# Making the first layer norm of six blocks on a transposed copy of x

## The chip, the cores and the metric

The kernel runs on one core of a Trainium2 chip. The time is the device time of one execution in microseconds (us); the lower the better. The engines are TensorE (PE), VectorE (DVE), ScalarE (ACT) and GpSimd (POOL); SyncE (SP) issues most DMAs, in the order of its queue. Each engine runs its own list of instructions in order, and semaphores order them between the engines.

## The reference

Two decoder-like layers over x of 2 x 1024 x 256 with a context of 2 x 64 x 192:

```python
x = x + L0_xattn(layernorm(x), ctx)    # 16 heads, softmax; then relu(out @ W1 + b1) @ W2 + b2
x = x + L0_ffn(layernorm(x))           # 8 experts, top 2, rank-16 LoRA on a shared wi (1024), relu, wo
x = x + L1_xattn(layernorm(x), ctx)    # one head, softmax
x = x + L1_ffn(layernorm(x))           # linear, plus pooled @ disha

def _layernorm(x, axis=-1, eps=1e-05):
    m = jnp.mean(x, axis=axis, keepdims=True)
    v = jnp.var(x, axis=axis, keepdims=True)
    return (x - m) / jnp.sqrt(v + eps)
```

The change is in the first of the four norms. Everything is float32.

## The kernel before

The 2048 tokens are cut into 8 blocks (NBLK) of 256 tokens (T), each two tiles of 128 (NT = 2); the 256 features are two chunks of 128 (KC = 2). A product in float32 is made of three fast passes: each operand is split into a high part (suffix _h, a rounding by ScalarE) and a low part (suffix _l, the rest, by VectorE or GpSimd), and `three` multiplies high by high, low by high and high by low.

The order of the work is written out by hand, once per engine, in a function `body(a, f, c, h)`. It holds four blocks at different stages: h is in its first norm and its queries, a in the first attention, f in the feed-forward layer with the experts, c in the second layer. Body i has a = i, f = i - 1, c = i - 2 and h = i + 1 where these exist; bodies 0 to 7 run one after the other, then `drain` and `end`. "Body 3" below is the one with h = 4.

A norm j runs in these steps, each on its engine. VectorE: `norm_stats` (mean and variance; negated mean nm, variance plus eps ve). GpSimd: `scale` (rs = ve to the power -1/2; nmr = nm times rs). ScalarE: `normalise` (xn = x * rs + nmr, one instruction per tile, with token on the partition). TensorE: `transposes` (four 128x128 transposes of xn into a bank of PSUM, so that the feature is on the partition). ScalarE: `high` copies the bank to xta_h (for the first norm), VectorE: `low` makes xta_l. `a_queries(h)` multiplies them with the query weights. Norm 1 has the tiles xin, xn1, xta; norms 2, 3 and 4 the same with xmid/xtf, x2/xtc and x3/xtd.

Names used further: at_h and at_l are the two parts of the masked low-rank activations of block f; `f_first` multiplies them (128x256 matmuls, at_* by lb_*), `c_scores` multiplies xtc by g (128x64 matmuls) and stands ahead of it. `weights_shift` and `weights_exp` are the softmax of those scores (sc). oa_h and oa_l are the parts of the attention's output; `attended_low` (GpSimd) makes oa_l, and `a_hidden` (TensorE) needs it. `gated` (GpSimd) makes xg in two operations, `sum_low` makes hid_l, `hidden_low` makes hs_l, `residual` makes xr from xin. SP's queue holds, for each block, the load of x (xin) and twelve small copies of the queries into the tile stack (`stack_q`).

## Time and profile before

| | us |
|---|---|
| median of 3 runs | 365.21 (364.08 to 367.74) |
| the profiled execution's own time | 364.53 |
| its span, first to last instruction | 362.6 |
| one body in the steady part (from GpSimd's last norm factor of one body to that of the next) | 37.70 |

The span is what the trace shows; the execution's own time has 1.9 us more around it. Times with a point in the text, such as 147.93, are us from the span's start. In a timeline row the bracket at the end says how long the engine sat idle before the row and which result ended that. PE is TensorE's matmuls and PEld its weight loads, which run beside them. Matmuls are pipelined: the next one starts before the last one's printed end, so what a group takes of TensorE's time is the distance between the starts.

### The profile page before, as it was taken

Reading aid. Unit: us, or ns where it says so; the run is one execution under the profiler, and the core shown is the slowest. Engines: PE = TensorE matmul, PEld = TensorE weight load, DVE = VectorE, ACT = ScalarE, POOL = GpSimd, SP = SyncE. Lnnn points to the kernel's source line nnn. Section 1 sums busy time; section 2 is a strip of 40 time slices with the busy share of each in tenths; the row PEclk is TensorE's granted clock in tenths of the full one; section 3 lists DMA queues with packets and bytes.
Section 4 is the critical chain, followed back from the end, with each engine's and each line's share of the span. In section 5 each row is a group of like instructions: output and inputs, shape, how many; then the busy total and the mean of one; then the engine's idle time right before and its main releaser. Section 6 shows DMA issues by size and latency. Waiting matters only on the chain.

```text
span 362.6 us, 6594 instructions
## 1 busy us (share of the span) xinstructions
PE 320.7 (88%) x2565; PEld 292.8 (81%) x2565; DVE 237.6 (66%) x646; ACT 182.5 (50%) x358; POOL 146.9 (41%) x163
## 2 busy tenths in 40 slices
PE   3636896999999999999999999999999997998584
PEld 2524896899979997999898989998899887997573
DVE  3856388635886578667766876767676682656464
ACT  3246734671667355745665465555573646244110
POOL 1914570654065406460447133722563246134301
PEclk9968899899999999999999999999999999999955
DMA  7679130004000310031003100220011000000000
GB/s 248 171 227 360 53 81 2 0 5 112 2 3 7 97 45 0 2 90 48 13 0 71 46 31 2 62 57 29 2 44 45 32 0 3 0 31 0 2 29 29
DMA packets 14238, 18.85 MB, mean 52 GB/s; under 512 B 2144, under 2 KB 10464, under 8 KB 13952
## 3 DMA queue, kind: packets, MB, share of 16 engines
q1 hardware_dynamic: 12336, 15.12, 14.9%
q10 hardware_dynamic: 1872, 3.31, 2.6%
q8 instruction: 20, 0.33, 0.4%
q14 instruction: 10, 0.08, 0.1%
HBM read 9.51 MB, written 2.62 MB: 33 GB/s over the span
## 4 chain that ended last, share of the span: by engine, by line
PE 73%; ACT 12%; DVE 8%; DMA 2%; SPq 1%; issue 1%; POOL 1%
PE psI L281 24%; PE psI L421 10%; PE psP L281 9%; PE psT L281 6%; PE psS L281 5%; PE psT L296 4%; ACT hs L727 3%; ACT hs_h L732 3%; PE psP L362 3%; PE psS L325 2%; PE psP L363 2%; PE psS L348 2%; PE psP L534 2%; ACT r L747 2%; ACT qu_h L706 1%
## 5 line engine op out<-in xcount | busy, mean ns | idle before, releaser
L1280 POOL TENSOR_TENSOR rs<-ve,mhalf 128x2 f32<-128x2 f32 x30 | 21.4, 712 | 112.9 <-DVE ve L927 112.9
L1297 POOL TENSOR_TENSOR hid_l<-r,hid_h 128x512 fp32r<-128x512 f32 x32 | 40.7, 1286 | 18.9 <-ACT hid_h L752 18.9
L747 ACT ACTIVATE r<-psI,first 128x256 f32<-128x256 f32 x60 | 25.0, 472 | 34.9 <-PE psI L421 34.9
L421 PE MATMUL psI<-at_h,lb_h 128*128 128x256 f32 x120 | 36.6, 305 | 4.3 <-DVE at_l L998 3.0
L421 PE MATMUL psI<-at_h,lb_l 128*128 128x256 f32 x120 | 34.5, 287 | 0.0
L421 PE MATMUL psI<-at_l,lb_h 128*128 128x256 f32 x120 | 34.3, 286 | 0.0
L1291 POOL TENSOR_TENSOR hs_l<-hs,hs_h 128x512 fp32r<-128x512 f32 x16 | 20.5, 1282 | 31.5 <-ACT hs_h L732 30.6
L1006 DVE SCALAR_TENSOR_TENSOR r<-psI,nbi,r 128x256 f32<-128x256 f32 x60 | 25.6, 476 | 11.7 <-PE psI L421 11.6
L947 DVE RECIPROCAL rec<-psP 128x256 f32<-128x256 f32 x16 | 28.0, 1753 | 7.4 <-PE psP L363 7.4
L421 PEld LDWEIGHTS psI<-at_h,lb_h 128*128 128x128 f32 x120 | 23.3, 194 | 8.6 <-DVE wc_l L1199 3.2
L281 PE MATMUL psI<-xtf_h,wi_h 128*128 128x256 f32 x120 | 24.5, 286 | 0.0
L281 PE MATMUL psI<-xtf_l,wi_h 128*128 128x256 f32 x120 | 24.0, 282 | 0.0
L281 PE MATMUL psI<-xtf_h,wi_l 128*128 128x256 f32 x120 | 23.9, 281 | 0.0
L711 ACT ACTIVATE stack<-psP 16x2048 fp32r<-16x2048 f32 x8 | 14.9, 1867 | 17.2 <-PE psP L333 17.2
L421 PEld LDWEIGHTS psI<-at_h,lb_l 128*128 128x128 f32 x120 | 23.4, 195 | 0.0
L421 PEld LDWEIGHTS psI<-at_l,lb_h 128*128 128x128 f32 x120 | 23.3, 194 | 0.0
L943 DVE TENSOR_REDUCE mx<-psS 128x16 f32<-128x1024 f32 x15 | 18.3, 1217 | 7.6 <-PE psS L325 7.6
L716 ACT ACTIVATE ex<-psS 128x512 f32<-128x512 f32 x32 | 18.3, 602 | 9.1 <-PE psS L348 9.1
L752 ACT ACTIVATE hid_h<-r 128x512 fp32r<-128x512 f32 x32 | 19.9, 629 | 5.2 <-DVE r L1006 5.1
L696 ACT ACTIVATE xn<-x,nmr,rs 128x256 f32<-128x256 f32 x28 | 15.3, 594 | 12.1 <-POOL nmr L1282 11.4
L296 PE MATMUL psT<-first,xn 128*128 128x128 f32 x120 | 18.9, 279 | 1.8 <-ACT xn L696 1.8
L696 ACT ACTIVATE xn<-xmid,nmr,rs 128x256 f32<-128x256 f32 x16 | 8.8, 595 | 21.8 <-POOL nmr L1282 21.8
(258 smaller groups left out, 931.4 us busy)
## 6 DMA issues: line engine op xcount, KB each, us to landing
stack<-qu_h SPq DMA_DIRECT2D x60, 64.0 KB, 2.1
xin<-in_x SPq DMA_DIRECT2D x8, 256.0 KB, 2.8
stack<-qu_l SPq DMA_DIRECT2D x32, 64.0 KB, 2.0
out<-x ACTq DMA_DIRECT2D x7, 256.0 KB, 2.0
raw_wi<-in_wi SPq DMA_DIRECT2D x1, 1024.0 KB, 7.1
raw_wo<-in_wo SPq DMA_DIRECT2D x1, 1024.0 KB, 10.5
kv<-in_kv SPq DMA_DIRECT2D x2, 384.0 KB, 9.7
raw_w<-in_w ACTq DMA_DIRECT2D x1, 512.0 KB, 7.8
```

The source lines that it names most:

```text
L281: last = mm(out, lhs(a, c), rhs(b, c), start=start and q == 0 and k == 0, stop=stop and q == 2 and k == n - 1, **kw)
L296: last = nc.tensor.transpose(bank[:, c * T + t * P:c * T + (t + 1) * P], XN[j][:, t, c * P:(c + 1) * P], ident)
L421: last = mm(bank[:, k * T:(k + 1) * T], (WH, WL)[x]["lb"][:, 0, f * P:(f + 1) * P], AT[y][:, which, :], start=False, stop=q == 2, skip_gro ...
L696: A(XN[j][:, t, :], src[:, t, :], ACT.Identity, scale=lnst[j][4][:, t:t + 1], bias=lnst[j][5][:, t:t + 1]).then_inc(S(f"ln{j}_xh"), 1)
L716: A(EX[:, 2 * d:2 * d + 2, :], S_(d % 2).rearrange("p (k n) -> p k n", k=2), ACT.Exp, scale=SCALE).then_inc(S("ex"), 1)
L747: last = A(R1[:, f, :], bank[:, k * T:(k + 1) * T], ACT.Relu, bias=cols[:, BI + f:BI + f + 1])
L752: A(HH[:, 2 * u:2 * u + 2, :], R1[:, 2 * u:2 * u + 2, :], ACT.Identity).then_inc(S("hidh"), 1)
L947: V.reciprocal(REC[:, m, :], P_(m)[:, T:2 * T]).then_inc(S("rec"), 1)
L1006: last = V.scalar_tensor_tensor(out=R1[:, f, :], in0=bank[:, k * T:(k + 1) * T], scalar=nbi[:, f:f + 1], in1=R1[:, f, :], op0=MAX, op1=ADD)
L1280: G_.tensor_tensor(rs[:, :], ve[:, :], mhalf[:, :], ALU.pow).then_inc(S(f"ln{j}_rs"), 1)
L1291: G_.tensor_tensor(HS[1][:, two, :], HS32[:, two, :], as32(HS[0][:, two, :]), ALU.subtract).then_inc(S("hsl"), 1)
L1297: G_.tensor_tensor(HL[:, two, :], R1[:, two, :], as32(HH[:, two, :]), ALU.subtract).then_inc(S("hidl"), 1)
```

## The change

For h of 2 and more (the third block and those behind it; BY_PE = 2) the first norm no longer goes through a normalised xn1 and transposes. The host gives x a second time, transposed (xt, one 128x512 tile per block, feature on the partition). The statistics still come from xin with the token on the partition, so the two factors of each token (rs and nmr, now side by side in the 128x4 tile moments) have to get from one value per partition to one value per column: SP writes the tile to DRAM (2 KB) and reads these 2 KB back into every partition (across, 128x512). GpSimd multiplies and adds (`across_norm`, in place in xn1), ScalarE's `across_high` and VectorE's subtraction split the result from SBUF.

Moved with it: `norm_stats(1, h)` of VectorE from the middle of body h - 1 to the end of body h - 2; one `sum_low` of GpSimd behind `attended_low`; the load of x in SP's queue from ahead of a block's `load_across` to behind the last block's query copies, which is the same place among the other transfers; TensorE's wait for x3 from the first norm's transposes to the second norm's.

SP:

```diff
-                    sp.wait_ge(S("ln1_xh"), b * NT)
+                    sp.wait_ge(S("ln1_xh") if b <= BY_PE else S("ln1_st"), b * NT)
                     sp.wait_ge(S("xres"), b)
                 sp.dma_start(XIN, x_v[b]).then_inc(S("x_in"), 16)
+
+            def load_across(b):
+
+                if b == BY_PE:
+                    sp.wait_ge(S("ln1_T"), b)
+                sp.wait_ge(S("ln1_l"), b)
+                sp.dma_start(xn1[:, :], io["xt"][b * P:(b + 1) * P, :]).then_inc(S("xt_in"), 16)
+                sp.wait_ge(S("ln1_nmr"), b + 1)
+                sp.dma_start(dr_mom.rearrange("(p q) -> p q", p=P), moments[:, :]).then_inc(S("mom_out"), 16)
+                sp.wait_ge(S("mom_out"), (b - BY_PE + 1) * 16)
+                sp.dma_start(across[:, :], dr_mom.unsqueeze(0).broadcast_to([P, 2 * T])).then_inc(S("mom_in"), 16)
...
             for b in range(1, NBLK):
-                if b > 1:
-                    load_x(b)
+                if b >= BY_PE:
+                    load_across(b)
                 stack_q(b, 0)
                 stack_q(b, 2)
                 stack_q(b, 1)
+                if b + 1 < NBLK:
+                    load_x(b + 1)
```

TensorE, in `body`:

```diff
                     f_first(f, 3)
-                if H_:
-                    if C_:
-                        pe.wait_ge(S("x3"), (c + 1) * NT)
+                if H_ and h < BY_PE:
                     transposes(1, h, T_(1))
...
                     values1()
                 if A_:
+                    if C_:
+                        pe.wait_ge(S("x3"), (c + 1) * NT)
                     transposes(2, a, T_(1))
```

ScalarE (the calls of `normalise` and `high` are kept for h below BY_PE) and VectorE, in `body`:

```diff
+            def across_high(b):
+                act.wait_ge(S("xt_n"), b - BY_PE + 1)
+                A(XTA[0], XT, ACT.Identity).then_inc(S("ln1_h"), 1)
...
                     high(1, h, XTA, T_(1))
+                elif H_:
+                    across_high(h)
...
                     low(1, h, XTA, T_(1))
+                elif H_:
+                    dve.wait_ge(S("ln1_h"), h + 1)
+                    V.tensor_tensor(XTA[1], XT, as32(XTA[0]), SUB).then_inc(S("ln1_l"), 1)
...
                     low(3, f, XTC, T_(0))
+                if a + 2 < NBLK:
+                    dve.wait_ge(S("x_in"), (a + 3) * 16)
+                    norm_stats(1, a + 2, XIN)
```

GpSimd:

```diff
+            def across_norm(b):
+
+                four = across[:, :].rearrange("p (n q t) -> p q t n", n=P, q=2)
+                row = lambda q: four[:, q].unsqueeze(1).broadcast_to([P, KC, NT, P])
+                parts = XT.rearrange("p c (t n) -> p c t n", t=NT)
+                pool.wait_ge(S("xt_in"), (b - BY_PE + 1) * 16)
+                pool.wait_ge(S("mom_in"), (b - BY_PE + 1) * 16)
+                G_.tensor_tensor(parts, parts, row(0), ALU.mult).then_inc(S("xt_s"), 1)
+                pool.wait_ge(S("xt_s"), b - BY_PE + 1)
+                G_.tensor_tensor(parts, parts, row(1), ALU.add).then_inc(S("xt_n"), 1)
...
                     gated(f)
+                if H_ and h >= BY_PE:
+                    across_norm(h)
+                if F_:
                     sum_low(f, 0)
-                    sum_low(f, 1)
                 if a == 0:
                     low_weights("w2", 0, 1)
                 if A_:
                     attended_low(a, 0)
                     attended_low(a, 1)
+                if F_:
+                    sum_low(f, 1)
```

What this does to the order of the instructions, at three places. VectorE, from the last result of body 2 (xtc_l) into body 3, before:

```order
L931 TENSOR_TENSOR xtc_l<-psT,xtc_h 128x512
L998 TENSOR_TENSOR at_l<-psT,at_h 128x512
L1019 TENSOR_TENSOR sc<-psT,gb 128x128
L1022 TENSOR_REDUCE mx<-sc 128x2
L1024 TENSOR_TENSOR sc<-sc,mx 128x128
L919 BN_STATS st<-xin 128x6 x2
L924 BN_AGGR mv<-st 128x2 x2
L926 TENSOR_SCALAR nm<-mv 128x2
L927 TENSOR_SCALAR ve<-mv 128x2
L1029 TENSOR_REDUCE sum<-sc 128x2
```

and now:

```order
L957 TENSOR_TENSOR xtc_l<-psT,xtc_h 128x512
L945 BN_STATS st<-xin 128x6 x2
L950 BN_AGGR mv<-st 128x2 x2
L952 TENSOR_SCALAR nm<-mv 128x2
L953 TENSOR_SCALAR ve<-mv 128x2
L1024 TENSOR_TENSOR at_l<-psT,at_h 128x512
L1045 TENSOR_TENSOR sc<-psT,gb 128x128
L1048 TENSOR_REDUCE mx<-sc 128x2
L1050 TENSOR_TENSOR sc<-sc,mx 128x128
```

The statistics of the first norm (st, mv, nm, ve of xin) stood behind the small scores' shift (sc) and now stand between xtc_l and at_l.

GpSimd in body 3, from the first norm's factors to oa_l, before:

```order
L1280 TENSOR_TENSOR rs<-ve,mhalf 128x2
L1282 TENSOR_TENSOR nmr<-nm,rs 128x2
L1303 TENSOR_TENSOR xg<-crow,gate 128x512
L1307 TENSOR_TENSOR xg<-xg,xmid 128x512
L1297 TENSOR_TENSOR hid_l<-r_49,hid_h 128x512 x2
L1286 TENSOR_TENSOR oa_l<-o,oa_h 128x256 x2
L1291 TENSOR_TENSOR hs_l<-hs_58,hs_h 128x512 x2
```

and now:

```order
L1312 TENSOR_TENSOR moments<-ve,mhalf 128x2
L1314 TENSOR_TENSOR moments<-nm,moments 128x2
L1346 TENSOR_TENSOR xg<-crow,gate 128x512
L1350 TENSOR_TENSOR xg<-xg,xmid 128x512
L1323 TENSOR_TENSOR xn<-xn,across 128x512
L1325 TENSOR_TENSOR xn<-xn,across 128x512
L1340 TENSOR_TENSOR hid_l<-r_49,hid_h 128x512
L1329 TENSOR_TENSOR oa_l<-o,oa_h 128x256 x2
L1340 TENSOR_TENSOR hid_l<-r_49,hid_h 128x512
L1334 TENSOR_TENSOR hs_l<-hs_58,hs_h 128x512 x2
```

Two operations over xn and across stand ahead of the first hid_l, and the second hid_l is behind oa_l.

TensorE in body 3, from `f_first` to `a_hidden`, before:

```order
L421 MATMUL psI<-at_h,lb_h 128x256
L421 MATMUL psI<-at_h,lb_l 128x256
L421 MATMUL psI<-at_l,lb_h 128x256
L296 MATMUL psT<-first,xn 128x128 x4
L281 MATMUL psS<-oa_h,w_h 128x256 x2
L281 MATMUL psS<-oa_h,w_l 128x256 x2
L281 MATMUL psS<-oa_l,w_h 128x256 x2
```

and now:

```order
L441 MATMUL psI<-at_h,lb_h 128x256
L441 MATMUL psI<-at_h,lb_l 128x256
L441 MATMUL psI<-at_l,lb_h 128x256
L301 MATMUL psS<-oa_h,w_h 128x256 x2
L301 MATMUL psS<-oa_h,w_l 128x256 x2
L301 MATMUL psS<-oa_l,w_h 128x256 x2
```

The four transposes of xn are gone, and `a_hidden` follows `f_first` directly.

## Rows read from the trace of the kernel before

**Rows 1.** The page: the span, and TensorE's busy time, share and count.

```profile
span 362.6 us, 6594 instructions
...
PE 320.7 (88%) x2565; PEld 292.8 (81%) x2565; DVE 237.6 (66%) x646; ACT 182.5 (50%) x358; POOL 146.9 (41%) x163
```

**Rows 2.** Busy time by engine in one steady body: us, PE, PEld, DVE, ACT, POOL, PEclk.

```profile
129.25:166.95 37.70, 36.76 (x316) 34.12 (x315) 27.14 (x77) 21.52 (x44) 16.02 (x19) 1.00 0.14 36
```

**Rows 3.** Waits of TensorE over the span: total us, times, longest.

```profile
PE psT L281 <- DVE xtc_l L931: 2.7, 6, 0.5
```

**Rows 4.** Timeline of TensorE where body 3 begins: start us, us, instruction.

```profile
134.60 0.41 PE L281 MATMUL psT<-g_h,xtc_h 128*128 128x64 f32 x2 [0.51 <-DVE xtc_l L931]
...
135.73 0.39 PE L281 MATMUL psT<-g_l,xtc_h 128*128 128x64 f32 x2
135.96 0.36 PE L421 MATMUL psI<-at_h,lb_h 128*128 128x256 f32 x1
```

**Rows 5.** Timeline of VectorE over the same border.

```profile
133.85 0.69 DVE L931 TENSOR_TENSOR xtc_l<-psT,xtc_h 128x512 fp32r<-128x512 f32 x1 [0.59 <-ACT xtc_h L701]
134.46 0.68 DVE L998 TENSOR_TENSOR at_l<-psT,at_h 128x512 fp32r<-128x512 f32 x1
...
137.02 0.75 DVE L919 BATCH_NORM_STATS2 st<-xin 128x6 f32<-128x256 f32 x2
...
138.16 0.16 DVE L927 TENSOR_SCALAR ve<-mv 128x2 f32<-128x2 f32 x1
138.23 0.28 DVE L1029 TENSOR_REDUCE sum<-sc 128x2 f32<-128x128 f32 x1
```

**Rows 6.** Timeline of TensorE at the transposes of the first norm, body 3.

```profile
147.93 0.60 PE L296 MATMUL psT<-first,xn 128*128 128x128 f32 x4
148.28 0.48 PE L281 MATMUL psS<-oa_h,w_h 128*128 128x256 f32 x2
148.60 0.40 PE L281 MATMUL psS<-oa_h,w_l 128*128 128x256 f32 x2
...
151.24 0.40 PE L281 MATMUL psP<-xta_h,wq_h 128*128 128x256 f32 x2
```

**Rows 7.** Timeline of GpSimd in body 3.

```profile
138.40 0.69 POOL L1280 TENSOR_TENSOR rs<-ve,mhalf 128x2 f32<-128x2 f32 x1 [8.18 <-DVE ve L927]
139.17 0.20 POOL L1282 TENSOR_TENSOR nmr<-nm,rs 128x2 f32<-128x2 f32 x1
139.32 1.04 POOL L1303 TENSOR_TENSOR xg<-crow,gate 128x512 f32<-128x512 f32 x1
...
141.74 1.28 POOL L1297 TENSOR_TENSOR hid_l<-r,hid_h 128x512 fp32r<-128x512 f32 x1
...
146.50 1.43 POOL L1286 TENSOR_TENSOR oa_l<-o,oa_h 128x256 fp32r<-128x256 f32 x2 [1.66 <-ACT oa_h L721]
```

**Rows 8.** Timeline of ScalarE in body 3.

```profile
146.69 0.42 ACT L721 ACTIVATE oa_h<-o 128x256 fp32r<-128x256 f32 x1 [0.27 <-DVE o L949]
...
148.86 0.60 ACT L701 ACTIVATE xta_h<-psT 128x512 fp32r<-128x512 f32 x1
```

**Rows 9.** DMA issues: queue, count, KB each, median us from issue to landing.

```profile
xin<-in_x SPq DMA_DIRECT2D x8, 256.0 KB, 2.8
...
out<-x ACTq DMA_DIRECT2D x7, 256.0 KB, 2.0
...
ks<-dr_kdh SPq DMA_DIRECT2D x2, 256.0 KB, 4.0
...
dr_kdh<-kd_h SPq DMA_DIRECT2D x1, 256.0 KB, 2.5
```

**Rows 10.** Timeline of TensorE where body 1 begins.

```profile
62.01 0.49 PE L421 MATMUL psI<-at_h,lb_h 128*128 128x256 f32 x1 [3.02 <-DVE at_l L998]
```

**Rows 11.** Timeline of GpSimd and VectorE in body 0, at the same moment.

```profile
47.87 1.27 POOL L1314 TENSOR_TENSOR xr<-xin,kept 128x512 f32<-128x512 f32 x1
47.91 1.52 DVE L1199 TENSOR_TENSOR ga_l<-raw_ga,ga_h 128x272 fp32r<-128x272 f32 x1
```

More of the change, by code:

```diff
@@ L31 @@
 SROWS = 3 * PW + HEADS
+BY_PE = 2
 EPS = 1e-5
@@ L158, in build @@
     lnst = {j: (sb(f"st{j}", [P, NT * 6]), sb(f"mv{j}", [P, NT * 2]), sb(f"ve{j}", [P, NT]), sb(f"nm{j}", [P, NT]),
-                sb(f"rs{j}", [P, NT]), sb(f"nmr{j}", [P, NT])) for j in (1, 2, 3, 4)}
+                sb(f"rs{j}", [P, NT]), sb(f"nmr{j}", [P, NT])) for j in (2, 3, 4)}
+    moments = sb("moments", [P, 2 * NT])
+    lnst[1] = (*(sb(n, [P, NT * w]) for n, w in (("st1", 6), ("mv1", 2), ("ve1", 1), ("nm1", 1))),
+               moments[:, 0:NT], moments[:, NT:2 * NT])
+    across = sb("across", [P, 2 * T])
+    XT = r3(xn1, KC)
     lg, srt, srtd, srte = (sb(n, [P, NT * EXPERTS]) for n in ("lg", "srt", "srtd", "srte"))
@@ L830, in body @@
                     high_weights("w2")
-                if H_:
+                if H_ and h < BY_PE:
                     normalise(1, h, XIN)
@@ L840, in body @@
                     first_relu(f, 3)
-                if H_:
+                if H_ and h < BY_PE:
                     high(1, h, XTA, T_(1))
+                elif H_:
+                    across_high(h)
                 if a == 0:
@@ L1135, in body @@
                     weights_shift(c)
-                if H_:
+                if H_ and h < BY_PE:
                     dve.wait_ge(S("x_in"), (h + 1) * 16)
@@ L1150, in body @@
                     attended(a, 1)
-                if H_:
+                if H_ and h < BY_PE:
                     low(1, h, XTA, T_(1))
+                elif H_:
+                    dve.wait_ge(S("ln1_h"), h + 1)
+                    V.tensor_tensor(XTA[1], XT, as32(XTA[0]), SUB).then_inc(S("ln1_l"), 1)
                 if a == 0:
@@ L1393, in _ @@
             end(NBLK - 1)
-IN = ["x", "a1", "first", "kept", "wq", "kv0", "vrows", "kv1", "passing", "w1", "w2", "ga", "lb", "late", "wi", "wo",
+IN = ["x", "xt", "a1", "first", "kept", "wq", "kv0", "vrows", "kv1", "passing", "w1", "w2", "ga", "lb", "late", "wi", "wo",
       "wc"]
```

2 lines of the change are left out of this document (added).

## Prediction

> **What bounds the kernel now.** I read the page first: TensorE is busy 320.7 of 362.6 us, the other engines far less [rows 1]. Then the table of busy time by stretch: in a steady body TensorE works 36.76 of 37.70 us, at full clock [rows 2]; VectorE has 10.6 us free there, ScalarE 16.2, GpSimd 21.7. Then TensorE's waits: the one that comes back in six bodies is 0.5 us for xtc_l, VectorE's last result of the body before [rows 3, 4]. So an instruction taken from TensorE is worth its issue time, and a result that TensorE waits for, or would wait for with less than about 0.5 us of cover, is on the path too. I then went along the timelines of one body (body 3: a = 3, f = 2, c = 1, h = 4) at the two places where the change puts something ahead of such a result.
>
> **What goes from TensorE.** Four transposes in each of bodies 1 to 6. The group starts at 147.93 and the next matmul at 148.28 [rows 6], so it takes 0.35 us. But the matmuls behind it (a_hidden) need oa_l, and GpSimd ends its second oa_l at 146.50 + 1.43 = 147.93 [rows 7]: today the transposes cover that handoff. A result reaches a waiting TensorE some 0.06 us after its end (xtc_l ends at 133.85 + 0.69 = 134.54, the matmul starts at 134.60 [rows 4, 5]). So a_hidden starts at about 147.99 and not at 147.93: **0.29 us gained per body, 1.7 us in six.** This uses ends of GpSimd, which are rough; the bounds are 0.2 and 0.4. The first norm's two ScalarE normalisations leave as well; ScalarE is not on the path, so they are worth nothing. Its split xta_h stays where it stood, behind the last relu (148.86 [rows 8]), and xta_l behind it is not later than now.
>
> **What VectorE's statistics cost in their new place.** They took 138.23 - 137.02 = 1.21 us of VectorE's time [rows 5], behind the low part at_l and the scores' shift, in a stretch where no one was late. Now they stand between xtc_l and at_l. at_l started at 134.46 and will start at 135.67, ending at 135.67 + 0.68 = 136.35; TensorE reaches its first matmul with at_l, the one at 135.96, after twelve small matmuls that need xtc_l only [rows 4], so it waits until 136.35 + 0.06 = 136.41. **0.45 us lost per body, in bodies 2 to 6: 2.25 us.** What follows (first relu, second factor) hangs on those matmuls and moves along; the shift and the exponential of the small scores move by about 0.1 us and have the 0.45 us as cover. In body 1 there is no xtc_l and TensorE already waits 3.02 us for at_l [rows 10], so the statistics come on top in full: **1.21 us.** Body 7 has none. The wait for x at the new place costs nothing: the load of x stays where it was in SP's queue, behind the query copies, and lands 2.8 us after its issue [rows 9], several microseconds before the end of the body. The wait for x3 moves to a later place of TensorE, where x3 is long there.
>
> **What GpSimd and the DMA add: a new chain with a deadline.** Two operations over 128x512 stand ahead of attended_low, and they wait for two DMAs in a row. With all times at body 3's old clock:
> statistics end at 134.46 + (138.32 - 137.02) = 135.76, where 138.32 is 138.16 + 0.16 [rows 5]; both factors end 1.05 us later (138.32 to 139.37 now [rows 5, 7]), at 136.81. SP is idle then: its last work, the load of the transposed x, needs only xta_l of the block before, so it landed long ago. The write of the factors: 2.0 us as a 256 KB store, 2.5 as the other store to DRAM [rows 9]; no row has packets of 16 bytes; I take 2.0, the row of the stores in the steady part, since the amount is small. The read of 2 KB into each partition: 2.8 us as x, 4.0 as the keys' read back, which ran in the crowded start [rows 9]; the steady one is nearer, 2.8. That gives 141.7 with 0.1 for handoffs, and gated is done by then (it takes 141.74 - 139.32 = 2.42 us [rows 7], so it ends at 139.2).
> The two operations: the trace has 1.28 us for two contiguous operands and 1.04 where one of them repeats a single element [rows 7], so fetching one operand is worth 0.24 us. The factors lie 16 bytes apart, which no row shows. Bounds: 1.04, and 2.56 (as if double the elements went through). I take one more fetch, 1.28 + 0.24 = 1.52 us, 3.1 us for both with their handoff. Then hid_l, 1.28. Sum: 141.7 + 3.1 + 1.3 = 146.1. attended_low starts today at 146.50, after ScalarE's oa_h, and all of that moves with TensorE by 0.45, to 146.95. **0.8 us to spare: no cost.** In body 1 TensorE is 1.2 us later and not 0.45, so more is to spare. The second hid_l, now behind attended_low, ends at 147.93 + 0.45 + 1.28 = 149.7, and GpSimd's next work needs what a_hidden makes only then: free.
> The Trainium skill, page "GPSIMD Engine Reference", section "Performance pitfalls for Q7 kernels", speaks against this layout: a read whose step is over 8 bytes costs about half as much again per element. By that rule each operation would be 1.28 x 1.5 = 1.92 us, the sum 146.9 and the spare nearly nothing; no row of the trace shows it.
>
> **Two-operand collisions.** A 272-wide subtraction of VectorE with both operands in SBUF took 1.52 us while GpSimd ran a 1.27 us operation, where a 512-wide one with one operand in PSUM takes 0.68 [rows 5, 11]: it was held until GpSimd had finished. The changed xta_l reads two SBUF operands. It wants to start when xta_h ends, 148.86 + 0.60 + 0.45 = 149.9 [rows 8], and GpSimd's moved hid_l is over at about 149.7; the first matmul that needs the split follows at 151.24 + 0.45 - 0.29 = 151.4 [rows 6]. The last step of the scores' shift (two SBUF operands as well) now meets gated and may be held by up to 1.04 us [rows 7]; what waits for it is an exponential that stands in ScalarE's queue behind the first relu, and that comes 0.45 us later too. Nothing in the sum for both, 0.2 us a body at worst.
>
> **Sum.** -1.7 + 2.25 + 1.2 = +1.8 us on the profiled execution's own 364.5: 366.3. The median of the three runs is 0.7 above that execution, so the median moves to about 367.0; between the two I say 366.6. The work taken from TensorE is real, but the statistics are moved onto a path with less cover than they are long.
>
> **Rivals.**
> (1) The new chain on GpSimd is late (slower). Place: attended_low of bodies 2 to 6, which a_hidden waits for. Price: every 0.1 us of the chain over its 0.8 us to spare costs 0.5 us in five bodies. One bad bound is enough to bring it in: a read of 4.0 us gives 0.4 late, operations at 2.56 us each 1.3 late, all three bounds together 0.5 + 1.2 + 2.1 - 0.8 = 3.0 late, 15 us. It decides (slower by over 1%, 3.7 us) from (3.7 - 1.8) / 5 = 0.4 us late. For it: three durations that the trace doesn't show in this form stand in a row. Against: none of them needs to be at its bound, and the DMA queues are nearly empty then (share 0.14 [rows 2]). A typical case, 0.9 us late: 366.6 + 4.5 = 371.1.
> The rule of the Trainium skill on wide steps, named above, would by itself only use up the 0.8 us.
> (2) The statistics cost bodies 2 to 6 nothing, because TensorE's queue there has more cover than I read. Then only body 1 pays: -1.7 + 1.2 = -0.5, 364.7. For it: the row shows no wait for at_l in those bodies today. Against: at_l ends at 135.14 and is wanted at 135.96, 0.8 us of cover against 1.21.
> (3) Faster by over 1%: six times 0.35 us is 2.1, and more than 3.7 is wanted. It needs that taking ScalarE's normalisation and the transposes away also ends other waits, and 0.94 us per body is all that TensorE idles [rows 2].
> (4) The change doesn't do what it says: the order of instructions shows 24 transposes fewer and the moved statistics, so no.
>
> **How the numbers follow.** Forecast, chain in time: 0.52. Rival (1): 0.30, of it 0.23 past the 1% mark. Rival (2): 0.14. Rival (3): 0.04. A measurement of this kernel can tell about 1%, 3.7 us, from no change. Faster 0.04, slower 0.23, and same 0.73. The range reaches down to rival (2) and a little under it for the spread of the runs (the lowest of before is 1.1 below the median), 364.2, and up to rival (1)'s typical case, 371.0; the corner of all bounds stays outside.
>
> **What would show it.** In the changed profile: the body's length 37.70 becomes about 37.86 in bodies 2 to 6. A wait of TensorE for at_l of 0.4 to 0.5 us in those bodies and of about 4.2 in body 1; statistics right behind xtc_l. The write of the factors near 2.0 us, the broadcast near 2.8, the two operations near 1.5 each, and no GpSimd idle ended by oa_h turned into a wait of TensorE for oa_l above 0.1. If TensorE waits for oa_l by 0.4 us and more, rival (1) holds; if it never waits for at_l, rival (2). I would be wrong altogether if the broadcast read, 128 reads of the same 2 KB, were slowed by that: nothing here shows such a read.

## The result, and the profile after

The changed kernel takes **370.97 us** (median of 4 executions, 370.74 to 371.66); the kernel before took 365.21 (364.08 to 367.74). The ratio is 1.0117, with a 95% interval of 1.0064 to 1.0169: slower by about 1.2%. The two medians alone are 1.6% apart; over which executions the ratio is formed is not known here. The profiled execution took 370.95 us with a span of 369.1 (before: 364.53 and 362.6), so the two spans, 6.5 us apart, show the difference that the times show. (A ratio leaves out executions more than 1.5% above the fastest of the same kernel; a median given beside it is over all of them, so the two can differ a little.)

The page answers to [rows 1]: span, busy time, share and count.

```profile
span 369.1 us, 6572 instructions
...
PE 322.3 (87%) x2541; PEld 293.3 (79%) x2541; DVE 243.0 (66%) x646; ACT 177.2 (48%) x346; POOL 165.7 (45%) x175
```

TensorE has 24 matmuls fewer and ScalarE 12 instructions fewer, as foreseen; GpSimd has 12 more and 18.8 us more work. TensorE's busy time rose all the same, by 1.6 us. Busy time stretches when the clock is low (in body 3 the matmuls with at_l start 0.21 us apart for a while, and 0.12 us apart otherwise), so that is a first hint at the clock.

To see where 6.5 us went I cut both spans at the same instruction, the first transpose of the low-rank activations (psT<-first,am) of TensorE in each body. In body 3 of the kernel before it starts at 133.02, 1.58 us ahead of the first row of [rows 4]. The table of stretches of the changed kernel: start and end, length, then busy time of PE, PEld, DVE, ACT, POOL, the granted clock (1.00 is 2.4 GHz, 0.50 is 1.2 GHz), DMA share and GB/s. Bodies 5 and 6 (37.92 and 37.94) read like body 4.

```profile
60.34:99.00 38.66, 34.07 (x274) 31.38 (x275) 23.37 (x65) 18.68 (x37) 18.39 (x19) 0.96 0.18 42
99.00:136.87 37.87, 36.84 (x309) 33.87 (x310) 28.05 (x79) 20.60 (x41) 19.13 (x21) 1.00 0.17 43
136.87:175.83 38.96, 37.95 (x311) 35.31 (x310) 27.58 (x77) 20.70 (x41) 19.15 (x21) 0.96 0.18 48
175.83:213.74 37.91, 36.68 (x311) 33.80 (x310) 27.58 (x77) 20.59 (x41) 19.14 (x21) 1.00 0.19 50
...
289.60:327.80 38.20, 35.24 (x294) 32.96 (x293) 21.47 (x66) 17.32 (x37) 13.95 (x16) 0.96 0.02 8
327.80:369.10 41.30, 28.97 (x201) 26.21 (x199) 21.34 (x66) 11.07 (x27) 10.62 (x12) 0.84 0.06 20
```

The same of the kernel before (body 3 is 37.70, bodies 4 to 6 are 37.70, 37.70 and 37.73, as in [rows 2]):

```profile
57.86:95.61 37.75, 34.40 (x278) 31.79 (x278) 23.34 (x65) 19.61 (x39) 15.35 (x17) 0.95 0.12 29
95.61:133.02 37.41, 36.82 (x313) 34.18 (x314) 27.45 (x79) 21.54 (x43) 16.02 (x19) 1.00 0.11 29
...
283.85:320.57 36.72, 33.77 (x293) 31.47 (x292) 21.46 (x66) 17.32 (x37) 13.96 (x16) 1.00 0.03 9
320.57:362.60 42.03, 29.75 (x201) 26.99 (x199) 21.50 (x66) 11.05 (x27) 10.61 (x12) 0.80 0.05 19
```

What lies ahead of the first mark is the start: 60.34 against 57.86. So, after minus before: start +2.48, body 1 +0.91, body 2 +0.46, body 3 +1.26, bodies 4, 5 and 6 +0.21, +0.22 and +0.21, body 7 +1.48, the tail (what follows body 7) −0.73. The bodies that the change touches (1 to 6) give 3.27 us; 3.23 us lie where the change does nothing that the sum had counted. Body 7 differs by its clock, 0.96 against 1.00, with the same work in it.

TensorE's waits over the span (total, times, longest), which answer to [rows 3]:

```profile
PE psI L441 <- DVE at_l L1024: 5.6, 6, 4.2
...
PE psP L301 <- DVE xta_l L957: 4.7, 1, 4.7
...
PE psT L301 <- DVE xtc_l L957: 2.7, 6, 0.5
PE psS L301 <- POOL oa_l L1329: 2.6, 2, 2.5
```

The wait for xtc_l is what it was. New are five short waits for at_l beside the long one of body 1, which grew from 3.02 [rows 10] to 4.2. The wait for xta_l is at the start and grew from 1.5 to 4.7. Of the two for oa_l, 2.5 was there before; 0.15 is new, in body 2.

Body 4 begins at 175.83. TensorE there, answering to [rows 4] and, in the last row, to [rows 6]:

```profile
177.41 0.41 PE L301 MATMUL psT<-g_h,xtc_h 128*128 128x64 f32 x2 [0.51 <-DVE xtc_l L957]
...
179.22 0.39 PE L441 MATMUL psI<-at_h,lb_h 128*128 128x256 f32 x1 [0.28 <-DVE at_l L1024]
...
191.25 0.50 PE L301 MATMUL psS<-oa_h,w_h 128*128 128x256 f32 x2
```

From the first low-rank matmul with xtc_l to the first that comes with at_l it was 134.60 to 135.96, 1.36 us; it is now 177.41 to 179.22, 1.81 us: 0.45 more. (The printed idle time is 0.28 only, since the ends of pipelined matmuls are modelled; starts are the safer reading.) From that matmul to the first with oa_h it was 12.32 us [rows 4, 6] and is 12.03: 0.29 less. Both are the sizes that the sum had.

VectorE over the border into body 3 shows why, beside [rows 5]: the statistics stand between xtc_l and at_l.

```profile
137.71 0.69 DVE L957 TENSOR_TENSOR xtc_l<-psT,xtc_h 128x512 fp32r<-128x512 f32 x1 [0.59 <-ACT xtc_h L721]
138.31 0.74 DVE L945 BATCH_NORM_STATS2 st<-xin 128x6 f32<-128x256 f32 x2
...
139.45 0.16 DVE L953 TENSOR_SCALAR ve<-mv 128x2 f32<-128x2 f32 x1
139.52 0.68 DVE L1024 TENSOR_TENSOR at_l<-psT,at_h 128x512 fp32r<-128x512 f32 x1
```

GpSimd in body 4, beside [rows 7]:

```profile
178.65 0.69 POOL L1312 TENSOR_TENSOR moments<-ve,mhalf 128x2 f32<-128x2 f32 x1 [5.61 <-DVE ve L953]
...
185.19 1.56 POOL L1323 TENSOR_TENSOR xn<-xn,across 128x512 f32<-128x512 f32 x1 [3.15 <-DMA across<-dr_mom]
186.83 1.54 POOL L1325 TENSOR_TENSOR xn<-xn,across 128x512 f32<-128x512 f32 x1
188.33 1.29 POOL L1340 TENSOR_TENSOR hid_l<-r,hid_h 128x512 fp32r<-128x512 f32 x1
189.76 1.43 POOL L1329 TENSOR_TENSOR oa_l<-o,oa_h 128x256 fp32r<-128x256 f32 x2
```

The new operations take 1.56 and 1.54 us, hid_l ends at 189.62, and oa_l starts at 189.76, 10.54 us behind the first at_l matmul. Before it started 146.50 − 135.96 = 10.54 behind it. So the chain is in time, but hardly 0.1 us is left of it. The DMA issues (count, KB, median us from issue to landing), which answer to [rows 9], show where the spare went:

```profile
across<-dr_mom SPq DMA_DIRECT2D x6, 256.0 KB, 3.7
...
kept<-in_kept SPq DMA_DIRECT2D x1, 212.0 KB, 6.4
...
dr_mom<-moments SPq DMA_DIRECT2D x6, 2.0 KB, 1.8
```

The write takes 1.8 and the broadcast read 3.7, where the prediction put 2.0 and 2.8. The last reading is the clock of TensorE in body 3, in windows of 2 us behind the two short waits:

```profile
140.00:142.00 2.00, 1.74 (x9) 1.74 (x10) 1.73 (x4) 0.35 (x1) 1.78 (x4) 0.66 0.07 9
142.00:144.00 2.00, 2.00 (x12) 2.00 (x11) 0.45 (x2) 1.53 (x5) 1.08 (x1) 0.50 0.01 0
144.00:146.00 2.00, 2.00 (x26) 1.52 (x25) 1.35 (x4) 1.08 (x3) 0.00 (x0) 0.98 0.44 91
```

For about 3.4 us TensorE ran at the lower of its two levels. Bodies 4 to 6 have the same two waits and no such dip (1.00 throughout); body 3 is 1.05 us longer than they are. In the kernel before the first of the two waits is there alone [rows 3, 4], and its bodies 2 to 6 have no dip.

That leaves three questions for the chip: is the loss in bodies 1 to 6 the moved statistics alone; is the dip in body 3 part of the change; and does the change delay the start?

### The profile page after: what moved, and what is told of

It reads as the page before. It is cut to its first block, busy times and chain, and to the rows that moved or that the text cites. A ratio compares the mean times of both kernels' runs of the same rounds, so it can differ in the third digit from the quotient of the medians.

```text
span 369.1 us, 6572 instructions
## 1 busy us (share of the span) xinstructions
PE 322.3 (87%) x2541; PEld 293.3 (79%) x2541; DVE 243.0 (66%) x646; ACT 177.2 (48%) x346; POOL 165.7 (45%) x175
## 4 chain that ended last, share of the span: by engine, by line
PE 67%; DVE 12%; ACT 11%; DMA 4%; POOL 3%; issue 1%; SPq 1%; POOLq 0%
PE psI L301 23%; PE psP L301 10%; PE psI L441 10%; PE psS L301 5%; PE psT L301 3%; ACT hs L751 3%; PE psT L316 3%; ACT hs_h L756 2%; PE psS L345 2%; PE psP L382 2%; PE psS L368 2%; PE psP L383 2%; PE psP L554 2%; ACT qu_h L730 1%; DVE kd_h L1235 1%
## 5 line engine op out<-in xcount | busy, mean ns | idle before, releaser
L1312 POOL TENSOR_TENSOR rs<-ve,mhalf 128x2 f32<-128x2 f32 x22 | 15.3, 698 | 55.3 <-DVE ve L953 55.3
L441 PE MATMUL psI<-at_l,lb_h 128*128 128x256 f32 x120 | 35.1, 292 | 0.0
L1312 POOL TENSOR_TENSOR moments<-ve,mhalf 128x2 f32<-128x2 f32 x8 | 6.1, 767 | 49.0 <-DVE ve L953 49.0
```

The source lines that it names most:

```text
L441: last = mm(bank[:, k * T:(k + 1) * T], (WH, WL)[x]["lb"][:, 0, f * P:(f + 1) * P], AT[y][:, which, :], start=False, stop=q == 2, skip_gro ...
L1312: G_.tensor_tensor(rs[:, :], ve[:, :], mhalf[:, :], ALU.pow).then_inc(S(f"ln{j}_rs"), 1)
```

## The experiments

Medians of the kernel before differ between chips (365.2 to 369.1), so ratios to the kernel before on the same chip are compared, and profiled executions body by body.

### The changed kernel again

No edit: the same file, to see how much of it repeats.

> The changed kernel once more, unaltered, for what varies from one execution to the next. The profiled execution of the changed kernel lost 2.5 us before body 1 (the first low-rank transposes at 60.34 and not 57.86), because GpSimd's 5.4 us operation on ks began at 9.56 and not 10.40 and held VectorE's kd_h. Theory A (chance: it depends on when the DMA of kept lands): some executions start body 1 at about 57.9 and the times spread by 2 to 3 us. Theory B (the change itself does it): every execution starts body 1 near 60.3 and the ratio stays at 1.012 to 1.017.

Measured: 371.55 us (370.77 to 372.53, 6 executions) against 366.44 (363.04 to 369.96, 17 executions); ratio 1.0164 (1.0115 to 1.0213). Bodies 38.69, 37.68, 38.99, 37.91, 37.91, 37.95, 38.22, the start 61.60. So it repeats, dip in body 3 and long start included. All ten executions of the changed kernel lie within 2 us, at 370.7 or more, while the kernel before spreads over 7 us. The ratio and the profiled start fit theory B; a start near 57.9, as theory A had it, was not seen.

### The start: GpSimd's block of constants

In the start VectorE's kd_h reads two operands in SBUF, and GpSimd fills `ks` with one operation over 16x2048. VectorE and then GpSimd in the changed kernel:

```profile
8.22 5.25 DVE L1235 TENSOR_TENSOR kd_h<-kt_h,first 128x256 fp32r<-128x256 f32 x2
13.40 0.68 DVE L957 TENSOR_TENSOR xta_l<-psT,xta_h 128x512 fp32r<-128x512 f32 x1
```

```profile
9.56 5.37 POOL L1426 TENSOR_SCALAR ks<-first 16x2048 fp32r<-16x2048 f32 x1 [0.17 <-POOL xr L1357]
```

And in the kernel before:

```profile
8.06 0.75 DVE L1203 TENSOR_TENSOR kd_h<-kt_h,first 128x256 fp32r<-128x256 f32 x2
10.00 0.69 DVE L931 TENSOR_TENSOR xta_l<-psT,xta_h 128x512 fp32r<-128x512 f32 x1 [1.19 <-ACT xta_h L701]
10.61 4.51 DVE L1251 TENSOR_TENSOR kb<-kt_h,first 128x1024 fp32r<-128x1024 f32 x1
```

```profile
10.40 5.37 POOL L1379 TENSOR_SCALAR ks<-first 16x2048 fp32r<-16x2048 f32 x1 [0.17 <-POOL xr L1314]
```

In the kernel before kd_h slips in ahead of the 5.37 us operation and takes 0.75; only kb, which also reads two SBUF operands, is held (4.51). In the changed kernel xr was done earlier, so `ks` starts at 9.56, and kd_h, which starts at 8.22 behind GpSimd's xr, is held by both for 5.25 us; xta_l, which TensorE waits for, stands behind it. The Trainium skill, page "SBUF — State Buffer", section "Who interferes with whom", says that a VectorE instruction with two SBUF inputs contends with a GpSimd instruction that reads SBUF; these rows agree (0.75 against 5.25 us for the same instructions). kd_h ends at 13.47, 1.46 us ahead of the printed end of `ks`, 14.93 (spans of GpSimd are rough). Which of them comes first goes with when the load `kept` lands, which GpSimd's xr waits for: 7.3 us after its issue before, 6.4 after. To take the collision out of both kernels I moved GpSimd's operation behind what VectorE has to do.

In the kernel before:

```
-            G_.tensor_scalar(ks[3 * PW:SROWS, :].rearrange("p (b h k) -> p b h k", b=BATCH, h=HEADS),
...
             last.then_inc(S("kb1"), 1)
+            pool.wait_ge(S("kd_l"), KC)
+            pool.wait_ge(S("kb1"), 1)
+            G_.tensor_scalar(ks[3 * PW:SROWS, :].rearrange("p (b h k) -> p b h k", b=BATCH, h=HEADS),
...
```

> The kernel before with one thing changed: GpSimd's 5.4 us operation on ks stands behind VectorE's kd_l and GpSimd's kb, so that it can't hold kd_h, xta_l or kb of VectorE. If that collision sets the start: kb of VectorE takes 1.2 us and not 4.5, TensorE's wait of 1.5 us for it goes, body 1 starts 1 to 3 us earlier and the time is 362 to 364 us. If the start is bound by the transfers of the query stack anyway: 365.

Measured: 365.42 (363.16 to 367.66, 12 executions); ratio 0.9989 (0.9952 to 1.0026). kb took 1.70 instead of 4.51 and TensorE's wait for it was gone, yet the start was 57.70 against 57.86. The two starts did not run at the same clock (the kernel before, then this version):

```profile
0.00:57.86 57.86, 38.91 (x233) 31.85 (x233) 35.27 (x72) 26.92 (x41) 26.80 (x23) 0.91 0.58 179
```

```profile
0.00:57.70 57.70, 42.17 (x232) 34.85 (x232) 33.67 (x72) 26.88 (x41) 27.39 (x23) 0.88 0.61 179
```

So some of what the edit gave may have gone to the clock, and that the wait for kb only covered other work is not shown. In the time no gain is seen; the interval leaves room for one of 0.5%.

The same edit in the changed kernel:

> The changed kernel with the same one thing changed. Theory A: against e2, which has the same start, only the bodies differ: +0.9 us in body 1, +0.2 in each of bodies 2 to 6 and what TensorE's clock takes, 1.9 to 4 us in all, so 365 to 367 us and a ratio to e2 of 1.005 to 1.011. Theory B: the difference to e2 stays at 5.8 us or more.

Measured: 368.85 (368.54 to 371.45, 6 executions); ratio 1.0104 (1.0049 to 1.0159). kd_h took 2.13 and the start was 58.57. Against the kernel of the experiment ahead, on the same chip, it is 3.4 us longer by the medians and 3.0 by the spans: start +0.87, body 1 +0.82, body 2 +0.34, body 3 +1.27, bodies 4 to 6 +0.20, +0.21, +0.14, body 7 0.0, the tail −0.8. Body 7 is 38.2 in both. So with the start put right, the change costs 3.0 us in bodies 1 to 6, about the same as in the first comparison (3.27), and 2.7 us of the changed kernel's time (371.55 − 368.85) were the start.

The opposite, the collision forced on the kernel before: `ks` ahead of xr.

```
             scale(1, 0)
-            pool.wait_ge(S("ld_kept"), 16)
-            residual(0)
             pool.wait_ge(S("ld_first"), 16)
...
             G_.tensor_scalar(ks[3 * PW:SROWS, :].rearrange("p (b h k) -> p b h k", b=BATCH, h=HEADS),
...
             pool.wait_ge(S("ks_ind"), 1)
+            pool.wait_ge(S("ld_kept"), 16)
+            residual(0)
```

> The kernel before with GpSimd's operation on ks ahead of xr, which makes it begin at about 7.5 in every execution, before VectorE's kd_h. If the collision costs what the changed kernel's start suggests: VectorE's kd_h takes 5 us, body 1 starts near 60.3 or later and the time is 367 to 369 us. If the start of the changed kernel was late for another reason: within 0.7 us of before.

Measured: 369.28 (368.29 to 370.41, 6 executions); ratio 1.0105 (1.0055 to 1.0155). kd_h took 3.81, the start was 60.62, bodies 2 to 6 stayed at 37.4 to 37.8. That is 3.9 us over its version with `ks` late (369.28 − 365.42), of which the profiled starts show 2.9 us (60.62 − 57.70). The edit also puts xr behind `ks`, so it is near to the collision of the changed kernel and not the same.

Does the change bring it on? The changed kernel has one input more (the transposed x), which could shift the loads. The kernel before with that input added and never read:

```
-IN = ["x", "a1", "first", "kept", "wq", "kv0", "vrows", "kv1", "passing", "w1", "w2", "ga", "lb", "late", "wi", "wo",
+IN = ["x", "xt", "a1", "first", "kept", "wq", "kv0", "vrows", "kv1", "passing", "w1", "w2", "ga", "lb", "late", "wi", "wo",
...
         "x": np.asarray(x).reshape(BATCH * SEQ, D),
+        "xt": np.asarray(x).reshape(NBLK, P, NT, KC, P).transpose(0, 4, 3, 2, 1).reshape(NBLK * P, KC * T),
```

> The kernel before with the transposed x only added to its inputs, read by no one. In the three profiles with that input the DMA of kept landed 5.2 to 6.4 us after its issue, in the three without it 6.6 to 7.3; with the earlier landing GpSimd's ks operation gets ahead of VectorE's kd_h. Theory C (where the inputs lie in DRAM decides it): kept lands in about 6 us, kd_h takes about 5 us, body 1 starts near 60.3 and the time is 2 to 3 us over before. Theory D (chance, or something else in the changed kernel): like before, within 1 us.

Measured: 367.80 (365.25 to 370.74, 10 executions) against 367.42; ratio 0.9999 (0.9961 to 1.0037). `kept` landed after 6.0 us and kd_h took 4.53, as theory C had it, but the time did not move from that of the kernel before on the same chip. The start of the profiled execution was 58.47 only, at a higher clock, 0.94:

```profile
0.00:58.47 58.47, 39.25 (x233) 31.91 (x233) 37.73 (x72) 26.74 (x41) 26.52 (x23) 0.94 0.57 177
```

The unread input does not make the time longer.

And the kernel before as it is, once more, to see whether the collision comes by itself:

> The kernel before once more, unaltered, for a second profile of its start. In its first profile kept landed after 7.3 us and kd_h escaped GpSimd's ks operation. If the landing varies from one execution to the next: another landing time, and if it is under about 6.5 us kd_h takes some 5 us and body 1 starts 2 us later for the same clock. If it is fixed without the transposed input: 6.9 to 7.3 us and kd_h 0.75. The bodies come out at 37.7 again.

Measured: 368.79 (366.38 to 370.06, 8 executions) against 369.13 (19 executions); ratio 0.9999 (0.9962 to 1.0037). In its profiled execution `kept` landed after 5.6 us, the start was 60.16, the span 366.7, with body 7 at 38.18. VectorE, then GpSimd:

```profile
8.62 4.22 DVE L1203 TENSOR_TENSOR kd_h<-kt_h,first 128x256 fp32r<-128x256 f32 x2
12.77 0.68 DVE L931 TENSOR_TENSOR xta_l<-psT,xta_h 128x512 fp32r<-128x512 f32 x1
```

```profile
8.93 5.37 POOL L1379 TENSOR_SCALAR ks<-first 16x2048 fp32r<-16x2048 f32 x1 [0.17 <-POOL xr L1314]
```

It is the picture of the changed kernel: kd_h held for 4.22, xta_l at 12.77. So the collision and the longer body 7 both occur in the kernel before too, with a span 4.1 us above that of its first profiled execution. Body 7 was 36.7 in four profiled executions of these kernels besides the first, and 38.1 to 38.2 in nine, in changed and unchanged ones alike; the clock in it is 1.00 in the five and 0.96 in the nine, so this difference is TensorE's clock.

In the six profiled executions with `ks` in its own place kd_h was held in five, with `kept` landing after 5.5 to 6.4 us, and free in one, the first of the kernel before, with 7.3. Of the three with the bodies of the kernel before two were held. So the kernel before that the first comparison rests on is the exception, and its +2.48 us of start are in part which execution was profiled. The price of the hold is seen at like clock: the starts with a clock of 0.91 to 0.92 are 57.35 to 57.86 with kd_h free (three) and 60.16 to 60.62 with kd_h held (three), 2.3 to 3.3 us more.

The second profile of the kernel before also gives a comparison of like with like, since kd_h is held and body 7 is 38.2 in both: the first profile of the changed kernel is 2.4 us longer (369.1 against 366.7), start +0.18, bodies 1 to 6 +2.92, body 7 +0.02, the tail −0.7. What stays open is how often each kernel meets the collision.

### The bodies: the statistics alone

The kernel before, `ks` late, with nothing of the change but the place of the statistics (transposes and normalisations as before, no transposed x):

```
-                if H_:
+                if H_ and h == 1:
                     dve.wait_ge(S("x_in"), (h + 1) * 16)
                     norm_stats(1, h, XIN)
...
                 if F_:
                     low(3, f, XTC, T_(0))
+                if a + 2 < NBLK:
+                    dve.wait_ge(S("x_in"), (a + 3) * 16)
+                    norm_stats(1, a + 2, XIN)
```

> e2 (before, ks operation late) with the first norm's statistics moved to where the change has them, transposes and all else as before. My theory: TensorE waits for at_l, +0.45 us in bodies 2 to 6 each and +1.2 in body 1, nothing gained: bodies 38.15 long and 3.4 us over e2, more if the clock dips in body 3. Rival (the moved statistics don't matter, the new chain does): as e2, bodies 37.7.

Measured: 371.69 (369.57 to 373.71, 10 executions) against 367.42; ratio 1.0113 (1.0063 to 1.0162). TensorE waited 5.6 us for at_l, six times, as in the changed kernel. The ten times lie in two groups, five at 369.6 to 370.1 (mean clock 0.952 to 0.954) and five at 373.3 to 373.7 (0.935); the profile is of the first group, so half of the executions lost more to the clock than it shows. Its bodies 3 and 4 (length, busy times, clock):

```profile
133.41:172.80 39.39, 38.40 (x315) 35.69 (x314) 27.99 (x77) 21.68 (x43) 16.11 (x19) 0.96 0.14 35
172.80:211.05 38.25, 37.02 (x316) 34.26 (x315) 27.95 (x77) 21.54 (x43) 16.13 (x19) 1.00 0.13 36
```

Bodies 4 to 6 are 38.25, 38.19 and 38.18 where 37.76, 37.71 and 37.77 stood, so the moved statistics cost 0.4 to 0.5 us per body, and body 3 has the clock dip here as well (39.39, clock 0.96): the dip needs nothing of the DRAM trip or the new operations. Body 1 was 39.74 long, at a clock of 0.91, where 37.86 at 0.95 stood. The changed kernel's 37.91 is this 38.2 less the 0.3 us of the transposes.

### The chain through DRAM

The changed kernel, `ks` late, without the trip through DRAM: `across` holds the constant 0.5. This version leaves out the first norm of blocks 2 to 7, whose x is multiplied by 0.5 and shifted by 0.5 in its place.

```
                 sp.dma_start(xn1[:, :], io["xt"][b * P:(b + 1) * P, :]).then_inc(S("xt_in"), 16)
-                sp.wait_ge(S("ln1_nmr"), b + 1)
-                sp.dma_start(dr_mom.rearrange("(p q) -> p q", p=P), moments[:, :]).then_inc(S("mom_out"), 16)
-                sp.wait_ge(S("mom_out"), (b - BY_PE + 1) * 16)
-                sp.dma_start(across[:, :], dr_mom.unsqueeze(0).broadcast_to([P, 2 * T])).then_inc(S("mom_in"), 16)
...
+            V.memset(across[:, :], 0.5).then_inc(S("across_set"), 1)
```

> e3 (the changed kernel, ks operation late) without the factors' trip: the write to DRAM and the read into every partition are left out, across holds a constant, so the first norm of blocks 2 to 7 is not computed. My theory (chain just in time): bodies 4 to 6 still 37.9, TensorE's wait for at_l stays, at most 0.1 us a body gained; whether the dip of the clock in body 3 stays shows if the late read of that body had a part in it. Rival 1 (chain late): bodies 37.7 and shorter.

Measured: 368.72 (367.52 to 370.33, 10 executions) against 367.42; ratio 1.0016 (0.9983 to 1.005). The bodies are 39.60, 37.61, 37.89, 37.96, 39.10, 37.90, 36.76. Body 1 has a clock of 0.91 here and 0.96 in the version with the trip (38.68). GpSimd in body 4:

```profile
178.88 1.55 POOL L1320 TENSOR_TENSOR xn<-xn,across 128x512 f32<-128x512 f32 x1
...
182.03 1.28 POOL L1337 TENSOR_TENSOR hid_l<-r,hid_h 128x512 fp32r<-128x512 f32 x1
186.69 1.43 POOL L1326 TENSOR_TENSOR oa_l<-o,oa_h 128x256 fp32r<-128x256 f32 x2 [3.38 <-ACT oa_h L741]
```

Body 4 begins at 172.73 here, so the first of the two operations comes 6.15 us into the body instead of 9.36, 3.2 us earlier. oa_l waits for ScalarE's oa_h again (3.38 us idle, where 1.66 stood in [rows 7]), and bodies 3, 4 and 6 are still 37.9. So the trip costs nothing in bodies 3 to 6; in body 2 it costs 0.2 (37.61 against 37.79). TensorE waits 5.6 us for at_l as before, and the dip is now in body 5. Its ratio is 0.9% below that of the version with the trip; I can attribute 0.2 us of that to body 2, and not the rest.

### Putting it right

The statistics behind at_l, all else as changed, `ks` late:

```
                 if F_:
                     lora_low(f)
+                if H_ and h >= BY_PE:
+                    dve.wait_ge(S("x_in"), (h + 1) * 16)
+                    norm_stats(1, h, XIN)
...
-                if a + 2 < NBLK:
-                    dve.wait_ge(S("x_in"), (a + 3) * 16)
-                    norm_stats(1, a + 2, XIN)
```

> e3 with the statistics behind at_l and not ahead of it, at the start of the next body. The wait for at_l goes (0.45 us in bodies 2 to 6, 1.2 in body 1), but the factors come 0.6 us later. In e3 oa_l starts just when it did, with about 0.1 us to spare, so a_hidden should now be late by 0.9 us: bodies 2 to 6 at 38.3, body 1 at 37.5, in all about 1 us over e3. If the chain had the 0.8 us to spare that I predicted: bodies 37.4, 3 us under e3.

Measured: 372.27 (368.38 to 373.07, 10 executions) against 367.42; ratio 1.008 (1.0043 to 1.0117). The bodies are 38.94, 38.96, 38.61, 38.55, 38.57, 38.67, 38.23. The short waits for at_l are gone (one of 3.0 is left, body 1), and there is no dip in bodies 2 to 6. Body 1 was expected at 37.5. But bodies 4 to 6 are 0.64 to 0.73 us longer than the changed kernel's; 0.4 was expected. GpSimd, then TensorE, in body 4:

```profile
185.26 1.56 POOL L1323 TENSOR_TENSOR xn<-xn,across 128x512 f32<-128x512 f32 x1 [3.40 <-DMA across<-dr_mom]
...
189.65 1.41 POOL L1329 TENSOR_TENSOR oa_l<-o,oa_h 128x256 fp32r<-128x256 f32 x2
```

```profile
191.11 0.51 PE L301 MATMUL psS<-oa_h,w_h 128*128 128x256 f32 x2 [1.00 <-POOL oa_l L1329]
```

The factors start 3.4 us into the body instead of 2.8, and the read took 4.3 us here (the write 1.4). oa_l ends at 191.06 and TensorE starts at 191.11 after waiting 1.00 us. This is the mechanism of rival (1), and it confirms that the changed kernel's chain had next to nothing to spare. The times of this version and of the one before it come from different chips, so whether it is 1 us longer, as expected, can't be told from them; the profiled spans are 371.1 and 367.2.

Then both hid_l of GpSimd behind both oa_l, in addition:

```
                 if H_ and h >= BY_PE:
                     across_norm(h)
-                if F_:
-                    sum_low(f, 0)
...
                     attended_low(a, 1)
                 if F_:
+                    sum_low(f, 0)
                     sum_low(f, 1)
```

> e8 with both hid_l operations of GpSimd behind oa_l, so that the chain from the statistics to oa_l is 1.3 us shorter. By my theory both waits are gone: a_hidden waits for neither, what is left is the gain of 0.29 us a body: bodies 2 to 6 at 37.4, body 1 at 37.4, no dip of the clock in body 3; 363 to 364.5 us, 1 to 2 us under e2 and some 7 under the changed kernel. If the second and later hid_l become late for f_out instead: bodies 37.7 and more.

Measured: **364.15** (361.31 to 366.27, 12 executions) against 367.26 (363.77 to 370.29, 23 executions); ratio 0.9922 (0.9881 to 0.9963): faster than the kernel before, and with that than the changed one. One steady body:

```profile
171.28:208.94 37.66, 36.66 (x311) 33.81 (x310) 28.18 (x77) 20.57 (x41) 19.23 (x21) 1.00 0.20 50
```

It is 37.6 to 37.7 in bodies 1 to 6, without a dip in them. In bodies 4 to 6 that is 0.07 us less than the kernel before, where the transposes that left are worth 0.29; 37.4 was expected. Over bodies 1 to 6 it is 0.14 us in all (225.85 against 225.99), and the span is 362.3 against 362.6: the profiled executions don't show where the 0.8% of the ratio lie. VectorE and GpSimd show a part of what takes the rest back:

```profile
187.77 1.46 DVE L1184 TENSOR_TENSOR xta_l<-xn,xta_h 128x512 fp32r<-128x512 f32 x1 [2.86 <-ACT xta_h L725]
```

```profile
186.14 2.54 POOL L1340 TENSOR_TENSOR hid_l<-r,hid_h 128x512 fp32r<-128x512 f32 x2
189.56 2.75 POOL L1334 TENSOR_TENSOR hs_l<-hs,hs_h 128x512 fp32r<-128x512 f32 x2 [0.88 <-ACT hs_h L756]
```

a_hidden does start 0.31 us earlier. But xta_l, with two SBUF operands since the change, now meets GpSimd's hid_l: 1.46 us instead of the 0.69 that it still took in the changed kernel. It ends at 189.23 and TensorE starts the queries at 189.28, with 0.19 us of the lead gone after their first matmuls. This is the price that the prediction named and put at nothing. The next product, hs by w (a_out), follows 6.23 us after a_hidden instead of 6.07; f_out (hid by wo) starts 0.09 us earlier in the body than before. Where the last of the lead goes behind it was not traced.

Body 1 waits 3.0 us for at_l, part of it behind the split of the weights wc. With that split moved behind at_l:

```
                 if F_:
                     first_relu(f, 1)
+                if a == 1:
+                    high_weights("wc")
...
-                    high_weights("wc")
...
                     norm_stats(1, h, XIN)
+                if a == 1:
+                    low_weights("wc")
...
-                low_weights("wc")
```

> e9 and, in the first bodies, the split of wc (ScalarE's wc_h and VectorE's wc_l) behind at_l of body 1, for which TensorE waits 3.0 us today: at_l some 1.4 us earlier, body 1 shorter by 1.4 us, and if the clock no longer dips after that wait by up to 3 us: 360 to 363 us.

Measured: 363.89 (360.8 to 366.43, 12 executions), beside it on the same chip; ratio 0.9906 (0.9865 to 0.9947). The wait fell only to 2.5, by 0.5 us where 1.4 was expected, and body 1 from 37.61 to 36.96, with its clock up from 0.95 to 1.00. In the total it can't be told from the version ahead; in its profiled execution body 7 had the dip (38.12 at a clock of 0.96, 36.73 at 1.00 in the version ahead).

Last, the two repairs of the bodies without moving `ks`, so that the changed kernel's start stays as it was:

> The changed kernel with the two repairs of e9 in the bodies (statistics behind at_l, both hid_l behind oa_l) but with GpSimd's ks operation where the change has it. The bodies are those of e9 (37.6), the start that of the changed kernel. So the time should lie under the changed kernel by what the bodies cost (3 to 4 us) and over e9 by what the collision at the start costs (2 to 2.5 us): 366 to 368 us. If the collision costs nothing in the end: 364.

Measured: 368.52 (365.26 to 369.69, 10 executions) against 369.13; ratio 0.9998 (0.9959 to 1.0038). The bodies are 37.77, 37.65, 37.66, 37.60, 37.72, 37.64, 36.73, no dip, and kd_h took 4.20 with a start of 59.35. The time is a little over the 366 to 368 expected. By the ratios, the bodies' repair is worth 1.2 to 1.7% against the changed kernel (1.0117, and 1.0164 when run again); in the profiled executions bodies 1 to 6 show 3.2 us of it, 0.9% (226.04 against 229.26). Against 0.9922 the start's would be worth 0.8%, some 2.8 us. The intervals are 0.4 to 0.5% to either side, the ratios come from different chips, the two profiled starts are only 1.0 us apart (59.35 at a clock of 0.94, 58.35 at 0.88), and in the kernel before the same edit showed no gain (0.9989), so the size of the start's part is not settled.

## Why the prediction came out as it did

The direction and the mechanism in the bodies were right: work taken from TensorE gains less than the statistics lose. The time, 370.97, was at the upper end of the range (364.2 to 371.0), 4.4 us above the forecast of 366.6, and the ratio was past the 1% within which the forecast lay, though its interval includes 1%. So the size was off. That the time lies inside the range at all, by less than 0.1 us, is luck: the upper end came from rival (1), a late chain, which is not what made the time long. Point by point:

- **The transposes: 0.29 us per body.** Measured 0.29 from the start of the at_l matmul to a_hidden, limited by oa_l's end as predicted. It held.
- **The statistics: 0.45 us in bodies 2 to 6.** Measured 0.45 by TensorE's starts, and 0.4 to 0.5 per body when only they were moved. It held; rival (2), no cost, is refuted.
- **Body 1: 1.21 us.** The first at_l matmul of the body came 5.36 us after its mark instead of 4.15, 1.21 later, and the body was 0.91 longer, which is 1.21 less the 0.29 of its transposes. It held.
- **A steady body of 37.86.** Measured 37.91 to 37.94 in bodies 4 to 6, a little over.
- **The operations with a 16-byte step: 1.52 us.** Measured 1.54 to 1.56, 21% above the contiguous 1.28. The Trainium skill, page "GPSIMD Engine Reference", section "Performance pitfalls for Q7 kernels", puts such a read at about half as much again, which gives an estimate of 1.92 us (1.28 x 1.5); the measurement does not agree with that size.
- **The chain: 0.8 us to spare.** The term that was mis-sized is the read: 2.8 was taken, from the load of x; the broadcast took 3.7 in the median of six (3.3 to 4.2), close to the other bound, 4.0. It left hardly 0.1 us, which was just enough in bodies 3 to 6 (the version without the trip has the same bodies) and 0.2 too little in body 2. Rival (1) did not decide the time, though 0.6 us and a slower read on that chain brought it in: with the statistics behind at_l TensorE waited 0.99 to 1.71 us for oa_l in each of bodies 1 to 6.
- **The scores' shift against gated.** Held for 1.04 us at 140.76, at no cost, as foreseen.
- **The sum: +1.8.** This is the step that failed. It priced the new wait for at_l by its length and took TensorE "at full clock [rows 2]" for granted. In body 3 the 0.51 us of waiting that was there before and the new 0.28 us were followed by 3.4 us at half clock, which cost 1.05 us more. The statistics alone bring that too; every one of the five profiled executions with the short at_l waits has one such dip in bodies 2 to 6, and none of the nine without them has. (Body 7, where no kernel has these waits, has a dip in kernels of both kinds.) So the dip belongs to the change: bodies 1 to 6 cost 2.9 to 3.3 us and not 1.8.
- **What lies outside the bodies.** The prediction named two-operand collisions and looked for them in the bodies; one that already stood in the kernel, in the start, it did not price. It went with a start 2.48 us longer in the first two profiled executions, and taking it out made the changed kernel 2.7 us faster. But it was there in two of three profiled executions with the bodies of the kernel before as well, so it is a difference between executions at least in part. The same is true of body 7's 1.48 us, which are clock. With both alike the spans differ by 2.4 us, against the 1.8 of the sum.

What stays open: why the dip falls into body 3 (in one version body 5) and not into the others with equal waits; why the ratios (1.0117 and 1.0164, over 4 us) are larger than the 2.4 us of the like profiles, and all ten executions of the changed kernel lay at the upper end where the kernel before varies over 7 us: the change may make the collision or the low clock more frequent by something other than the unread input (mean clocks of 0.940 to 0.954 stand beside 0.952 to 0.971 in the kernel before on the chip of the second run); and why dropping the DRAM trip moved the ratio by more than its bodies show. None of these was tried further.

## What to carry to other kernels

An instruction moved ahead of a result that the busiest engine awaits costs its length less the cover, and in a kernel that keeps TensorE full a short new wait can also cost clock behind it: allow for that in the range. A chain through DRAM must be priced by a transfer of its own kind, and a chain that reaches its deadline with 0.1 us left has no room for a second edit. When two kernels of this kind are compared, cut both spans at one instruction per body, look at the start apart, and profile each kernel more than once: one load that lands a microsecond earlier, with VectorE instructions of two SBUF operands beside a long GpSimd operation, went with a start 2.3 to 3.3 us longer, in changed and unchanged kernels alike.
